# Causal attention in a nine-stage kernel: logits computed in both orientations on 32-row tiles, later keys cleared after the exponential

## What was changed

The causal stage is written anew. One tick handles two heads of one sequence and a part of their tiles; a sequence has six ticks, a pair twelve. Each head's queries and keys take 32 partitions (16 channels, one row for the maximum and zeros), so that a product of one head has 32 rows of the array. Logits with the queries on the partitions are made and masked for the row maxima alone. The negated maxima are turned by PE and added to the queries as a seventeenth channel, for which the keys hold a one. Then logits are made again with the keys on the partitions, the maximum already in them and no mask; ScalarE writes their exponentials, GpSimd sets later keys to zero in the diagonal blocks, and they go into the value product as they are, in fp32, with a 32-column tile of the array for each head. A column of ones in the values gives the sums. The rotation is one product with a 16+16-channel table and one with a matrix that adds the halves. ScalarE's functions all come from one table, loaded once. The two sets share a ring of three double-bank PSUM slots, and everything else two banks. The loop's fill and drain are unrolled.

```diff
--- before.py
+++ after.py
@@ causal_stage @@
+    NSEQ, TICKS, PAIR_TICKS = 4, 24, 12
+    START = 36
+    KEYS_AT, TURN_AT, WEIGH_AT, VALUES_AT, OUT_AT = 12, 18, 20, 27, 38
+    ROUNDS = PAIRS // 2
+    LOOPS = (PAIRS * PAIR_TICKS - START) // TICKS
+    LAST = (PAIRS - 1) * PAIR_TICKS + OUT_AT + 2
+    GROUPS = (((3, 0),), ((0, 0), (2, P)), ((1, 0),))
+    TURNED_GROUPS = (((0, 0),), ((3, 0), (1, P)), ((2, 0),))
+    PACKED = (0, T, 2 * T - P, 3 * T - 3 * P)
+    WIDE = 4 * T - 6 * P
...
+        qr, kr = sb("qr", [P, 2, T]), sb("kr", [P, 2, T])
+        vp = sb("value_cols", [P, TB, 2, NKV2, 32])
+        nm = sb("nmax", [P, TB, P])
+        pt = sb("prob", [P, NH2, WIDE])
+        osb = sb("weighed", [P, T])
+        lns, rinv = one("logsum", [P, T]), one("sum_inverse", [P, T])
+        on = sb("normed", [P, T])
+        resid, ho = one("resid", [P, T]), one("ho", [P, T])
+        ident_b, mask_b = one("ident_bf16", [P, P], BF16), one("mask_bf16", [P, P], BF16)
+        slots = [ctx.enter_context(nc.psum_tensor(f"causal_slot{k}", [P, 2, T], F32)) for k in range(3)]
+        X = [ctx.enter_context(nc.psum_tensor(f"causal_spare{k}", [P, T], F32)) for k in range(2)]
...
+            def later_keys_cleared(i, g):
+                s, k = divmod(g - WEIGH_AT, 6)
+                wait(pool, exps, i, g - WEIGH_AT)
+                nc.gpsimd.sem_inc(pool_passed, 1)
+                j = 1 - k % 2
+                for mt, at in TURNED_GROUPS[k // 2]:
+                    view = pt[s % 2][:, 2 * j:2 * j + 2, PACKED[mt]:PACKED[mt] + P]
+                    last = nc.gpsimd.affine_select(view, view, [[0, 2], [1, P]], ALU.is_ge, 0.0, base=0, channel_multiplier=-1)
+                last.then_inc(cleaned.sem, 1)
...
+            def keys_copied(i, n, q):
+                wait(act, ks_ps, i, 2 * n + q)
+                wait(act, tlogits, i, (2 * n + q - 4) * 6 + 5)
+                nc.scalar.activation(kr[n % 2][:, q, :], X[1][:, :], ACT.Identity, bias=par("one_row")).then_inc(k_made.sem, 1)
+            def weighed_copied(i, s, k):
+                wait(act, o_ps, i, s)
+                wait(act, weighed, i, s - 2)
+                nc.scalar.activation(osb[s % 2][:, :], X[k][:, :], ACT.Copy).then_inc(o_copied.sem, 1)
+            def sums_inverted(i, s, k):
+                wait(act, sums_ps, i, s)
+                wait(act, inverted, i, s - 1)
+                nc.scalar.activation(lns[:, :], X[k][:, :], ACT.Ln).then_inc(sums_logged.sem, 1)
+                wait(act, sums_logged, i, s)
+                wait(act, weighed, i, s - 1)
+                nc.scalar.activation(rinv[:, :], lns[:, :], ACT.Exp, scale=-1.0).then_inc(inverted.sem, 1)
+            def exponentials(i, g):
+                s, k = divmod(g - WEIGH_AT, 6)
+                wait(act, tlogits, i, g - WEIGH_AT)
+                wait(act, o_ps, i, s - 2)
+                j, slot = 1 - k % 2, slots[(2 * g + 1) % 3]
+                for mt, at in TURNED_GROUPS[k // 2]:
+                    w = T - mt * P
+                    last = nc.scalar.activation(pt[s % 2][:, 2 * j:2 * j + 2, PACKED[mt]:PACKED[mt] + w], slot[:, :, at:at + w], ACT.Exp)
+                last.then_inc(exps.sem, 1)
...
+            def maximum(i, g):
+                s, k = divmod(g - KEYS_AT, 6)
+                wait(dve, logits, i, g - KEYS_AT)
+                if k == 0:
+                    wait(dve, m_ps, i, s - 2)
+                j, slot = k % 2, slots[2 * g % 3]
+                for t, at in GROUPS[k // 2]:
+                    heads = nm[s % 2][:, t, :].rearrange("p (h c) -> p h c", c=32)
+                    last = nc.vector.tensor_reduce(heads[:, 2 * j:2 * j + 2, HD2], slot[:, :, at:at + (t + 1) * P], AX, ALU.max,
+                                                   negate=True)
+                last.then_inc(maxes.sem, 1)
+            def queries_copied(i, n, q):
+                wait(dve, qs_ps, i, 2 * n + q)
+                wait(dve, tlogits, i, (2 * n + q - 4) * 6 + 5)
+                nc.vector.tensor_copy(qr[n % 2][:, q, :], X[0][:, :]).then_inc(q_made.sem, 1)
+            def maxes_added(i, s):
+                wait(dve, m_ps, i, s)
+                dst = qr[s // 2 % 2][:, s % 2, :]
+                nc.vector.tensor_tensor(dst, X[0][:, :], dst, ALU.add).then_inc(m_added.sem, 1)
...
+            def tiles(i, left, right, slot, j, group, turned):
+                regions = []
+                for t, at in group:
+                    w = T - t * P if turned else (t + 1) * P
+                    moving = slice(t * P, T) if turned else slice(0, w)
+                    diag = at if turned else at + t * P
+                    for b in range(2):
+                        rows = slice(32 * (2 * j + b), 32 * (2 * j + b + 1))
+                        last = nc.tensor.matmul(slot[:, b, at:at + w], left[rows, t * P:(t + 1) * P], right[rows, moving], start=True, stop=turned)
+                    regions.append(diag)
+                    if (t, at) != group[-1] and not turned:
+                        masks(slot, diag)
+                return last if turned else regions[-1]
+            def masks(slot, diag):
+                for b in range(2):
+                    last = nc.tensor.matmul(slot[:, b, diag:diag + P], ident_b[:, :], mask_b[:, :], start=False, stop=True)
+                return last
+            def keys(i, g, weighing):
+                s, k = divmod(g - KEYS_AT, 6)
+                if k == 0:
+                    wait(pe, q_made, i, s)
+                    wait(pe, k_made, i, s)
+                if weighing:
+                    wait(pe, exps, i, g - 2 - WEIGH_AT)
+                else:
+                    wait(pe, maxes, i, g - 3 - KEYS_AT)
+                n, q = s // 2, s % 2
+                return tiles(i, qr[n % 2][:, q, :], kr[n % 2][:, q, :], slots[2 * g % 3], k % 2, GROUPS[k // 2], False)
+            def keys_turned(i, g, more):
+                s, k = divmod(g - WEIGH_AT, 6)
+                if k == 0:
+                    wait(pe, m_added, i, s)
+                if more:
+                    wait(pe, maxes, i, g - 1 - KEYS_AT)
+                else:
+                    wait(pe, exps, i, g - 3 - WEIGH_AT)
+                n, q = s // 2, s % 2
+                return tiles(i, kr[n % 2][:, q, :], qr[n % 2][:, q, :], slots[(2 * g + 1) % 3], 1 - k % 2, TURNED_GROUPS[k // 2], True).then_inc(tlogits.sem, 1)
+            def step(i, g, base=None):
+                n, r = divmod(g, PAIR_TICKS)
+                b_here, d_here = there(base, g - KEYS_AT, 6 * NSEQ), there(base, g - WEIGH_AT, 6 * NSEQ)
+                if b_here:
+                    diag = keys(i, g, there(base, g - 2 - WEIGH_AT, 6 * NSEQ))
+                if d_here:
+                    keys_turned(i, g, there(base, g - 1 - KEYS_AT, 6 * NSEQ))
+                if b_here:
+                    masks(slots[2 * g % 3], diag).then_inc(logits.sem, 1)
+                for q, at in ((0, 6), (1, 0)):
+                    s = 2 * ((g - 18 - 6 * q) // PAIR_TICKS) + q
+                    if r == at and there(base, s, NSEQ):
+                        spare_free(pe, base, i, g, 0)
+                        wait(pe, maxes, i, 6 * s + 5)
+                        for t in range(TB):
+                            last = nc.tensor.transpose(X[0][:, t * P:(t + 1) * P], nm[s % 2][:, t, :], par("ident"))
+                        last.then_inc(m_ps.sem, 1)
+                if r == 0 and there(base, n, 2):
+                    spare_free(pe, base, i, g, 1)
+                    nc.tensor.matmul(X[1][:, :], par("avg2"), sq[:, :], start=True, stop=True).then_inc(ms_ps.sem, 1)
+                if r == 2 and there(base, n - 3, 2):
+                    spare_free(pe, base, i, g, 0)
+                    wait(pe, weighed, i, 2 * (n - 3) + 1)
+                    for q in range(2):
+                        last = nc.tensor.matmul(X[0][D * q:D * (q + 1), :], par("wo"), on[q][:, :], start=True, stop=True)
+                    last.then_inc(out_ps.sem, 1)
+                for q, at in ((0, 3), (1, 9)):
+                    s = 2 * (n - 2) + q
+                    if r == at and there(base, s, NSEQ):
+                        spare_free(pe, base, i, g, 1 - q)
+                        wait(pe, cleaned, i, 6 * s + 5)
+                        wait(pe, v_copied, i, n - 2)
+                        for mt in range(TB):
+                            for hh in range(NH2):
+                                last = nc.tensor.matmul(X[1 - q][32 * hh:32 * (hh + 1), mt * P:T], vp[s // 2 % 2][:, mt, q, hh // 2, :],
+                                                        pt[s % 2][:, hh, PACKED[mt]:PACKED[mt] + T - mt * P], start=mt == 0, stop=mt == TB - 1)
+                        last.then_inc(o_ps.sem, 1)
+                if r == 4 and there(base, n, 2):
+                    wait(pe, xn_made, i, n)
+                    for q in range(2):
+                        spare_free(pe, base, i, g, q)
```

(180 more changed lines are left out.)

354 lines of the change are left out of this document (85 added, 269 removed).

## What the kernel has to compute

```python
h = _rmsnorm(x, ln1_w)
q = (h @ wq.T).reshape(Bx, Tx, NH, HD).transpose(0, 2, 1, 3)
k = (h @ wk.T).reshape(Bx, Tx, NKV, HD).transpose(0, 2, 1, 3)
v = (h @ wv.T).reshape(Bx, Tx, NKV, HD).transpose(0, 2, 1, 3)
q = q * cos + _rotate_half(q) * sin
k = k * cos + _rotate_half(k) * sin
k = jnp.repeat(k, NREP, axis=1)
v = jnp.repeat(v, NREP, axis=1)
scores = jnp.einsum('bhtd,bhsd->bhts', q, k) / jnp.sqrt(jnp.float32(HD))
scores = jnp.where(causal[None, None], scores, jnp.float32(-1e+30))
att = jax.nn.softmax(scores, axis=-1)
y = jnp.einsum('bhts,bhsd->bhtd', att, v).transpose(0, 2, 1, 3).reshape(Bx, Tx, Cx)
x = x + y @ wo.T
```

## Baseline

| What | Value |
| --- | --- |
| time, median of 3 | 7196.71 us |
| the profiled execution | 7195.1 us, its span 7193.4 us |
| PE, DVE, ACT, POOL busy over the span | 81%, 55%, 51%, 32% |
| PE, DVE, ACT, POOL busy from 5600 to 5700 us, inside the causal stage | 82.95, 65.47, 66.33, 7.67 us |
| granted PE clock there | 0.96 |

### Its profile

One profiled execution on the slowest core, in us unless ns is written; L12 is line 12 of the kernel. 1 busy time (PEld: TensorE's weight loads), 2 busy tenths in 40 slices (PEclk: granted clock), 3 DMA queues, 4 the chain that ended last, 5 costly groups with the idle time before them and its releaser, 6 DMA issues. The chain is left out here.

```text
span 7193.4 us, 98886 instructions
## 1 busy us (share of the span) xinstructions
PE 5819.4 (81%) x30511; PEld 4278.1 (59%) x30511; DVE 3943.7 (55%) x6302; ACT 3656.8 (51%) x6311; POOL 2274.3 (32%) x1421
## 2 busy tenths in 40 slices
PE   2445453899999999999999998894448888879999
PEld 1112132677777777777777776882126565568888
DVE  2554512455555555555555554655436666667777
ACT  1333331566666666666666664441146666654443
POOL 6667300544455554544445540001210000000000
PEclk9667676999999999999999999997769999989999
DMA  1111022111111111111111101000010000000000
GB/s 35 32 32 34 18 103 78 50 51 47 49 50 45 51 51 49 47 49 49 47 50 47 48 27 35 18 26 20 29 61 10 10 6 9 9 28 17 17 17 12
DMA packets 199224, 263.02 MB, mean 37 GB/s; under 512 B 79616, under 2 KB 84096, under 8 KB 198176
## 3 DMA queue, kind: packets, MB, share of 16 engines
q1 hardware_dynamic: 180048, 240.54, 11.2%
q0 software_dynamic: 18688, 17.07, 1.3%
HBM read 199.74 MB, written 58.00 MB: 36 GB/s over the span
## 5 line engine op out<-in xcount | busy, mean ns | idle before, releaser
L1278 DVE TENSOR_REDUCE attn_nmax<-attn_logits 128x1 f32<-128x512 f32 x1024 | 705.1, 689 | 1280.0 <-PE attn_logits L1384 1274.0
L1384 PE MATMUL attn_logits<-attn_psi_high,attn_fq_high 128*128 128x512 f32 (+1 forms) x3072 | 1322.7, 431 | 65.3 <-POOL attn_psi_low L1099 56.5
L1099 POOL TENSOR_TENSOR attn_psi_low<-attn_psi,attn_psi_high 128x1536 fp32r<-128x1536 f32 x256 | 893.9, 3492 | 1228.5 <-ACT attn_psi_high L1176 1228.5
L1384 PE MATMUL attn_logits<-attn_psi_high,attn_fq_low 128*128 128x512 f32 (+1 forms) x3072 | 1211.2, 394 | 0.0
L1384 PE MATMUL attn_logits<-attn_psi_low,attn_fq_high 128*128 128x512 f32 (+1 forms) x3072 | 1210.4, 394 | 0.0
L1186 ACT ACTIVATE attn_prob<-attn_logits,attn_nmax 128x512 f32<-128x512 f32 x1024 | 701.3, 685 | 825.0 <-DVE attn_nmax L1278 823.9
L1384 PEld LDWEIGHTS attn_logits<-attn_psi_high,attn_fq_high 128*128 128x128 f32 (+1 forms) x3072 | 578.4, 188 | 328.8 <-issue 124.3
L1264 DVE SCALAR_TENSOR_TENSOR attn_psi<-attn_fk,attn_coef_c,attn_psi 128x512 f32<-128x512 f32 (+1 forms) x768 | 699.4, 938 | 104.2 <-POOL attn_fk L1079 51.7
L1384 PEld LDWEIGHTS attn_logits<-attn_psi_high,attn_fq_low 128*128 128x128 f32 (+1 forms) x3072 | 576.8, 188 | 134.8
L1384 PEld LDWEIGHTS attn_logits<-attn_psi_low,attn_fq_high 128*128 128x128 f32 (+1 forms) x3072 | 583.4, 190 | 106.5 <-issue 15.1
L1335 PE MATMUL attn_turning<-sb_params_attn,attn_prob 128*128 128x128 f32 x4096 | 616.8, 272 | 5.8 <-ACT attn_prob L1186 2.9
(11 more groups left out here) (402 smaller groups left out, 10417.3 us busy)
## 6 DMA issues: line engine op xcount, KB each, us to landing
attn_raw<-qk SPq DMA_DIRECT2D x128, 128.0 KB
attn_raw<-qk SPq DMA_DIRECT2D x128, 112.0 KB
tokens<-qkv_qkv SPq DMA_DIRECT2D x16, 768.0 KB, 3.4
attn_raw<-qk SPq DMA_DIRECT2D x128, 96.0 KB
attn_raw<-qk SPq DMA_DIRECT2D x128, 80.0 KB
token_emb<-hash_tables,token_idx POOLq DMA_INDIRECT x512, 2.4
qk<-qkv_qk SPq DMA_DIRECT2D x16, 512.0 KB
attn_raw<-qk SPq DMA_DIRECT2D x128, 64.0 KB
```

What stands on the lines that cost most here:

```text
L1099: nc.gpsimd.tensor_tensor(psi_lo[g % 2][:, :, :], psi[g % 2][:, :, :], psi_hi[g % 2][:, :, :].bitcast(F32), ALU.subtract).then_inc(psi_low ...
L1278: nc.vector.tensor_reduce(nmax[:, g % 2, t:t + 1], L[t][:, :], AX, ALU.max, negate=True).then_inc(maxes.sem, 1)
L1384: last = nc.tensor.matmul(L[t][:, :], a[n % 2][0:w, c, tt], b[g % 2][0:w, c, :], start=c == 0 and b is psi_hi and a is fq_high, stop=c == ...
```

## On the chip

New time over old: 0.9523, so faster.

The kernel takes 6856.35 us (median of 4, 6838.52 to 6867.90) against 7197.44 us in the same comparison: ratio 0.9523, 95% interval 0.9497 to 0.9549, 341 us less. The profiled execution took 6867.06 us, its span is 6865.5 us.

A forecast was written before the change was run, and what follows sets the result against it. PE was taken as the bound: 19.7 us a sequence, 20.5 with some waits, 656 us, plus 25 to 35 us for fill and drain: a stage of about 685 us, 320 less. Predicted 6870 us, range 6765 to 6980.

The forecast's parts named there:

- What limits the stage: Causal stage: PE sets the time at 19.7 us a sequence; VectorE and ScalarE need about 10 us each.
- PE's sum: Causal stage: PE's products per sequence, at 0.96 us for 512 columns, add up to 19.7 us.
- Logits with masks: Causal stage, per sequence on PE: two sets of logits, 5120 columns, 9.6 us, and sixteen masks about 1.8 us.
- The rest: PE per sequence: values 2.4, sums and halves-sums 2.9, mean square, projections and output 2.4, transposes of maxima 0.6 us.
- How far small tiles overlap: Logits products: 32-row tiles expected to overlap like 64-row ones, two heads at a time, 0.96 us for 512 columns.
- The ring of slots: Three logits slots: maximum 1.3, two heads' tiles 1.0, mask 0.3 us; about 2.6 us a tick, 16 us a sequence.
- Waits, fill and drain: Causal stage: some waits make 20.5 us a sequence, 656 us; filling and draining 28 more ticks adds 25 to 35 us.
- The way it could have ended slower: Logits: 32-row tiles not overlapping, two sets costing 19.2 us, PE about 29 us a sequence, about 7340 us; slower 0.05.
- the share of waits of the kernel before: In the no-overlap case, today's share of waits lifts PE's about 29 us to 35 us a sequence.

## Looking back

### Why the prediction came out right, and where it was off

The main cause of the 341 us is that TensorE, which limits the stage, now runs narrow products side by side. With the same products on all 128 rows, so that none of the logits overlap, the kernel took 7098.3 us, 242 us more than the changed kernel's 6856.35; with the value products issued head by head, so that four column tiles no longer run together, 6998.6 us, 142 us more. These are 384 us, more than the whole gain, so the second set of logits is paid for by overlap. That both losses would add in one kernel was not tried.

Beside it stands a cause that was not tested. Before, PE was idle 177 us of the stage, and 137 of them were waits for VectorE while the projections were made (85.0 us for the end of the chain that normalises their input and splits it into fp32r parts, 51.7 us for the one spare bank to be read). After, it is idle 25.5 us. No run put those waits back, so what their absence is worth is not shown. In the run on all 128 rows, PE is idle 26 us and busy 56 us longer than before, and its stage is 95 us shorter than before: there the shorter idle time, and not less work of PE, makes the gain, at a granted clock of 1.00 for 0.94.

**What limits the stage.** The prediction took PE. The trace after has it busy 640.5 of 666.0 us, where ScalarE and VectorE fell from about 655 and 661 us of work to 273 and 292. Adding about 100 and 120 us of work on those two engines, a copy or product each tick, cost 64 us. The stage was 55 us longer: PE was busy 31 us longer for the same products, at a lower granted clock (0.89 for 0.94), and idle 24 us longer, mostly waiting for ScalarE to empty the two spare PSUM banks. PE is the limit, but not with room to spare on those banks; the prediction had no such term.

**PE's sum.** It was forecast as 19.7 us a sequence, and two sequences take 39.7 us at full clock, 19.85 each. Errors cancel in it. Logits with masks were put at 9.6 + 1.8 = 11.4 us and take 20.6/2 = 10.3. The rest was put at 8.3 us and takes 9.05: the first projection's two 64-row products did not run together (1.29 us a sequence, not 0.48), because the second needs a bank that ScalarE is still reading; the values take 2.3 us, put at 2.4. The last 0.5 us is PE waiting for ScalarE to empty a spare bank, which the forecast counted apart from the sum.

**How far small tiles overlap.** The forecast was two heads at a time. In 8 of 12 ticks the two sets overlap as well, four row tiles at once, since they work on different heads: with both sets of a tick on the same heads the kernel took 6975.7 us, 119 us more. That run needed 45 us more of work at full clock; the rest went with a clock of 0.87 for 0.94. This step was missed, and the sum of logits was too long for it. The kernel as it was forecast, with two heads at a time, is that run: it lies 106 us above the forecast of 6870 us, at the very edge of the range. That the changed kernel landed within 14 us of 6870 is luck.

**The clock.** The prediction had no term for it. A pair of sequences lasts 39.7 us at full clock, but six pairs in a row, from 5470.8 to 5737.1 us, last 44.4 us each, with a fall of the granted clock in each: about 28 us in all. The mean clock of the stage is 0.94 before and after, which is why the difference came out without that term.

**The ring of slots.** The chain of maximum, second set and mask was put at 2.6 us a tick, below PE's sum. PE idles for maxima 1.9 us in the whole stage, so the ring does not set the tick, as forecast. It costs some overlap, though: in 2 of 12 ticks the second set waits for the maxima of the widest tile and starts only when the first set is through.

**Waits, fill and drain.** 20.5 us a sequence were forecast; the mean is 20.3, of which part is the lower clock. Filling and draining were put at 25 to 35 us. Measured are 25 us from the load of the parameters to the first logits and 27 us from the last start of the first set to the last store, 52 us in all. The stage was put at 1005 us before and 685 after, 320 us less; it took 1031 and 702, 329 us less. They were put 26 and 17 us too short, and the difference comes close because these errors mostly cancel.

**The way it could have ended slower.** 7340 us were named for 32-row tiles that do not overlap at all. With all logits on the same 32 rows, one product at a time, the kernel took 7713.4 us, 373 us above that, because the granted clock of the stage fell to 0.59; the prediction had nothing for this. With the same products on all 128 rows the clock stayed full. PE's own time there was close: 29 us a sequence forecast, and the stage took 891.4/32 = 27.9 us. What failed in this case is the share of waits of the kernel before, carried over to get 35 us: PE was busy 865 of those 891 us, and the kernel took 7098.3 us, still 1.4% less than before.

**GpSimd's part.** It clears the diagonal blocks beside the path. With sixteen more mask products a sequence on PE in its place the kernel took 6942.95 us, 87 us more.

### What to carry to other kernels

When an engine is 80% busy with products whose rows or columns are mostly zeros, count what they would take side by side: lay heads on partitions in steps of 32, issue tiles of different row or column groups next to each other, and let two streams of work use different groups. An interleaved issue order is part of that, as 2.36 us became 6.94 by the order of two loops. Once PE is full, full-array products between small tiles and banks that another engine is slow to empty cost time, while masks by select on an idle engine cost none here. A forecast by product counts should not inherit the waits of a kernel whose chain has gone, and its terms should be checked one by one: a right total can hide errors that cancel.

### What the runs showed of the hardware

TensorE's granted clock differed between kernels whose PE was busy alike. Over the causal stage:

| kernel | stage, us | PE busy | granted clock | stage x clock, us |
| --- | --- | --- | --- | --- |
| before | 985.9 | 82% | 0.94 | 927 |
| after | 666.0 | 96% | 0.94 | 626 |
| both sets on the same two heads | 771.3 | 97% | 0.87 | 671 |
| all logits on one group of 32 rows | 1506.0 | 99% | 0.59 | 889 |
| all logits on 128 rows | 891.4 | 97% | 1.00 | 891 |
| values head by head | 786.7 | 97% | 0.98 | 771 |
| extra work on ScalarE and VectorE | 721.3 | 93% | 0.89 | 642 |

The two with all logits on 32 or on 128 rows have the same products in the same order and differ in rows alone: 889 and 891 us at full clock, yet 615 us apart. With 32 rows a 512-column product lasts 2.0 us and more, as here with the array at its lower level, 1.2 GHz:

```profile
5699.77 2.02 PE L2355 MATMUL causal_spare<-causal_weighed,sb_params_causal 128*128 128x512 f32 x2
5701.72 3.78 PE L2268 MATMUL causal_slot<-causal_kr,causal_qr 32*128 32x512 f32 x4
```

With PE busy 99%, products that fill a quarter of the rows, one at a time, left the array at half speed most of the time. The kernel before held 0.94 with PE busy 82%, on products of 128 rows. In the run with extra work PE idled 0.92 us before 5816.27 us, and from 5816.27 to 5823 us the granted clock was 0.55; but after, PE idled 1.00 us before 5816.01 us and the clock stayed at 1.00, so such a wait does not explain the fall by itself. What sets the clock is not shown. Part of what an overlap is worth is clock, and it is not a fixed share: with both sets on the same heads it was about 60 of the stage's 105 us, with the value products head by head the clock rose to 0.98 instead.

The masks of the first set use the whole array between small tiles. After, the product behind a pair of masks starts 0.21 us behind their start when it has 32 rows, and 0.12 us when it uses the whole array too:

```profile
5800.90 0.29 PE L2276 MATMUL causal_slot<-causal_mask_bf,causal_ident_bf 128*128 128x128 bf16 x2
5801.11 0.59 PE L2268 MATMUL causal_slot<-causal_kr,causal_qr 32*128 32x384 f32 x2
...
5802.43 0.28 PE L2276 MATMUL causal_slot<-causal_mask_bf,causal_ident_bf 128*128 128x128 bf16 x2
5802.55 1.08 PE L2360 MATMUL causal_spare<-causal_zq,sb_params_causal 128*128 128x512 f32 x2
```

With all logits on 128 rows it is 0.11 us for these as well (5821.47 and 5821.58). The Trainium skill, "TensorEngine Tiling (Array Packing)", section "Key Properties", says that "Changing tiling mode (not just tile) drains the TensorE"; the gaps agree with that, though no run here isolates the drain.
